# Two graph layers on eight cores: first degrees from transposed blocks, and phases of four tiles

## The chip, the cores and the metric

One Trainium2 chip, eight cores, each with its own part of the output and no exchange between them. The metric is the device time of the slowest core in microseconds. A core has TensorE (PE, matrix products into PSUM; PEld is its weight load), VectorE (DVE), ScalarE (ACT), GpSimd (POOL) and SyncE (SP, whose queue issues the transfers here).

## The reference

Two layers on a graph of 4096 nodes with 256 features in float32. Only the first one matters here:

```python
deg  = sum(adj, axis=1)
dinv = (deg + 1) ** -0.5
aug  = dinv[:, None] * (adj + eye) * dinv[None, :]
x    = layernorm(x + relu(aug @ x @ weight))
```

The second layer is an attention over the same `adj` with two gates, again with a residual and a layer norm. The adjacency matrix is 64 MB, and every core needs all of layer one, since its 512 output rows of layer two draw on all nodes.

## The kernel before

Each core rolls the nodes so that its own 512 rows come first. Nodes are cut into 32 tiles of 128 and into 8 chunks of 512 (the rows of the result). Layer one is the sum over source tiles t of adj[chunk, t] times (dinv * x @ weight)[t]. A **block** is the transposed part of `adj` for one chunk and a few tiles, 128 partitions by 512 columns per tile, and arrives in `raw`, six places of two tiles (512 KB) each. Each float32 operand is split into a high part, which ScalarE writes (`high`), and a low part, which VectorE writes (`low`); TensorE forms high-high, high-low and low-high products in `unit` (twelve of 512 columns for a unit of two tiles, both halves of the features). The blocks of the diagonal get the identity added by GpSimd (`diagonal`).

A tile can be used only when its `dinv` is known, which needs the sum of a whole row of `adj`. So the tiles are taken in **phases** (`PHASES`): eight phases of two tiles, two of four, a last one of eight. Within a phase all eight chunks are visited (`chunk_order`, chunks of the next phase first), each visit being a unit; VectorE then adds the chunk's PSUM banks to `agg` (`keep`). Banks alternate between `bank_l` and `bank_a`.

Degrees of the next phase's tiles are gathered while a phase runs, from two sides. The left part (columns of tiles already passed) comes from the blocks that have been loaded anyway: GpSimd adds them up tile by tile in `left_sum` (`deg_left`), for every unit that is `summed`, and TensorE turns the partition sums around with one-column products in `left_degrees`. The rest comes from pieces of 1024 columns of the plain matrix, loaded into four places (`pieces`) and summed by ScalarE (`row_sum`). `degrees` (VectorE) joins the two, `roots` (GpSimd) raises to -1/2, `stationary_high` (ScalarE) and `stationary_low` (VectorE) write the scaled stationary operands, and TensorE waits for `sta_ready` before it opens the phase. `AHEAD` = 3 sets how many units before the end of a phase this chain starts. For phases 0 and 1 the full row is loaded and there is no left part.

The projection x @ weight is made in units of kind Y (`y_batch`); those of phases 0 to 3 run at the start, the others within the phases. SP issues every transfer in one queue in the order of `phase_steps`: blocks and row pieces interleaved, a block's place being taken again when its low part and its sum are done (`load_block`). Every engine works its list strictly in order, and every list is written out by hand through these orders and semaphores. The second layer (units A and E, turns, scores) runs within the last phase. `SETUP` names the phase in which the score rows are prepared, for which VectorE first builds `a_rep`.

Of the kernel before, what the change touches and what calls it, by code (L numbers as in the profile page):

```python
# [39 lines left out]
PHASES = [(0, 2), (2, 4), (4, 6), (6, 8), (8, 10), (10, 12), (12, 14), (14, 16), (16, 20), (20, 24), (24, 32)]  # L40
# [18 lines left out]
def summed(k, i):  # L59

    return i >= FIRST_SUMMED and k < phase_of(RT * i + RT - 1)


def chunk_order(k):

    if k == LAST:
        return list(range(CHUNKS))
    return sorted(range(CHUNKS), key=lambda i: (i < FIRST_SUMMED or i not in chunks_of(k + 1), not summed(k, i), -i))


def groups(k):
    a, b = PHASES[k]
    return [(t, min(t + RT, b)) for t in range(a, b, RT)]


def row_pieces(k):

    a, b = PHASES[k]
    first = a * P if a >= FIRST_SUMMED * RT else 0
    return [(st, w, c, min(c + PIECE, N)) for st in range(a, b) for w, c in enumerate(range(first, N, PIECE))]  # L80
# [22 lines left out]

class Unit:
# [3 lines left out]
    def __init__(self, kind, k=None, i=None, g=None, c=None, b=None):  # L108
        self.kind, self.k, self.i, self.g, self.c, self.b = kind, k, i, g, c, b
        self.tiles = groups(k)[g] if kind == "L" else BATCHES[b][1:] if kind == "Y" else (RT * c, RT * c + RT)  # L110
        self.count = self.tiles[1] - self.tiles[0]
        self.width = self.count * (D if kind == "Y" else CHUNK)
        self.ends = kind == "L" and g == len(groups(k)) - 1
        self.diagonal = kind == "L" and self.tiles[0] // RT == i
        self.summed = kind == "L" and summed(k, i)


def plan():

    units = [Unit("Y", b=b) for k in range(EARLY_Y) for b in batches_of(k)]  # L120
    for k in range(LAST):
        of_phase = [Unit("L", k, i, g) for i in chunk_order(k) for g in range(len(groups(k)))]
        for m, b in enumerate(batches_of(k + 1) if k + 1 >= EARLY_Y else []):
            of_phase.insert(4 + 2 * m, Unit("Y", b=b))
        units += of_phase
# [14 lines left out]
    place = result = diagonals = sums = 0  # L140
    loads, holders = [0] * RAW, [None] * RAW
    part_place, part_holders = 0, [None] * PARTS
    for n, u in enumerate(units):
# [9 lines left out]
        if u.kind in "LA":  # L153
# [3 lines left out]
            u.before = [old for old in holders[mine] if old]  # L157
# [44 lines left out]
def phase_steps(k):  # L202
# [4 lines left out]
    room = len(units) - AHEAD  # L207
    for j, u in enumerate(units):
        steps.append(("unit", u))
        upto = min(len(rows), -(-len(rows) * (j + 1) // room))  # L210
        steps += [("row", r) for r in rows[done:upto]]
        done = upto
# [14 lines left out]
def two_layers(nc, x, xt, rows, blocks, own, w0, w_sa, w_sat, a_cols, w_gc, b_gc, w_sum, w_self, b_ab, eye, out):  # L227
    with ExitStack() as ctx:
# [9 lines left out]
        nodes = sb("nodes", [P, TILES, D])  # L238
        sta_hi = sb("sta_hi", [P, STA, D], F32R)
# [10 lines left out]
        left_row = deg_left[:, 2, :]  # L250
        first_gc = deg_left[:, 3, 0:D + 2]
# [15 lines left out]
        w0_sb = nodes[:, TILES - 2:TILES, :]  # L267
        w0_hi, w0_lo = sb("w0_hi", [P, H, D], F32R), sb("w0_lo", [P, H, D], F32R)
        eye_sb = sb("eye_sb", [P, P])
        ones = sb("ones", [P, P])  # L270
# [27 lines left out]

        raw_in = [sem(f"raw_in{b}") for b in range(RAW)]
# [15 lines left out]
        rep_ready, rows_ready, setup_done = sem("rep_ready"), sem("rows_ready"), sem("setup_done")  # L315
# [23 lines left out]
        def raw_loaded(eng, u):  # L339

            eng.wait_ge(raw_in[u.place], 16 * u.load)

        def source(u):
            if u.kind == "Y":
# [6 lines left out]
        def banks_of(u):  # L351
            if u.kind == "L":
                return {"l": bank_l, "a": bank_a, "e": bank_e}[u.bank]
            if u.kind == "Y" and u.n < START[0]:
                return [(bank_e + bank_t)[u.n]]
            return bank_a if u.kind == "A" else bank_e

        def sta_slot(u, t):
            return t % STA if u.kind == "L" else SLOT[u.c] + t % RT
# [5 lines left out]
        def _(sp):  # L365
# [7 lines left out]
            def load_xt(k):  # L373
                for b, (a, z, after) in enumerate(XT_LOADS):
                    if after == k:
                        if z > TILES - 4:
                            sp.wait_ge(rows_ready, 1)
                        sp.dma_start(nodes[:, a:z, :], xt[:, a:z, :]).then_inc(xt_in[b], 16)
# [7 lines left out]
            def load_block(u):  # L386
                for old in u.before:
# [11 lines left out]

            sp.dma_start(w0_sb, w0).then_inc(w0_in, 16)  # L400
            load_xt(-2)
            load_xt(-1)
            for r in row_pieces(0):
                load_row(r)
            for k in range(LAST + 1):
                for n, (what, step) in enumerate(phase_steps(k)):
                    if k == 0 and n == 1:
                        sp.dma_start(eye_sb[:], eye).then_inc(eye_in, 16)
                    if what == "unit" and step.n == START[k] + 2:
# [3 lines left out]
                    elif step.kind in "LA":  # L413
# [11 lines left out]
                if k == SETUP - 1:  # L425
                    for dst, src in consts:
# [9 lines left out]
        def _(pe):  # L436
# [19 lines left out]
            def unit(u):  # L456
# [36 lines left out]
                ins.then_inc(unit_used, 1)  # L493

            def left_degrees(k):

                a, b = PHASES[k]
                done = max(u.sums for u in UNITS if u.summed and u.i in chunks_of(k) and u.k < k)
                pe.wait_ge(sums_done, done)
                for t in range(a, b):  # L500
                    ins = pe.matmul(bank_t[0][:, t - a:t - a + 1], deg_left[:, t // RT - FIRST_SUMMED, (t % RT) * P:(t % RT + 1) * P],
                                    ones[:, 0:1], start=True, stop=True)
                ins.then_inc(left_done, 1)

# [41 lines left out]
            for u in UNITS[:START[0]]:  # L546
                y_batch(u)
            for k in range(LAST):
# [39 lines left out]
        def _(dve):  # L588
# [28 lines left out]
            def degrees(k):  # L617
                a, b = PHASES[k]
                dve.wait_ge(row_done, ROWS_UPTO[k])
                ins = dve.tensor_reduce(degp1[:, a:b], deg_parts[:, a:b, :], AX_X, ALU.add)  # L620
                if a >= FIRST_SUMMED * RT:
                    dve.drain()
                    dve.wait_ge(left_done, sum(PHASES[j][0] >= FIRST_SUMMED * RT for j in range(k + 1)))
# [3 lines left out]
            def stationary_low(k):  # L627
                a, b = PHASES[k]
                dve.wait_ge(stahi_ready, k + 1)
                for t in range(a, b):  # L630
                    ins = dve.scalar_tensor_tensor(out=sta_lo[:, t % STA, :], in0=nodes[:, t, :], scalar=dinv[:, t:t + 1],  # L631
                                                   in1=sta_hi[:, t % STA, :].bitcast(F32), op0=ALU.mult, op1=ALU.subtract)
# [55 lines left out]
            dve.memset(ones[:], 1.0)  # L688
# [5 lines left out]
            for u in UNITS[:START[0]]:  # L694
                low(u)
            for u in UNITS[:START[0]]:
                dve.wait_ge(unit_used, u.n + 1)
                dve.tensor_copy(nodes[:, u.tiles[0]:u.tiles[1], :].rearrange("p t d -> p (t d)"),
                                banks_of(u)[0][:, 0:u.width]).then_inc(y_kept, 1)
            degrees(0)  # L700
            low(UNITS[START[0]])
            stationary_low(0)
            for k in range(LAST):
                units = UNITS[START[k]:START[k + 1]]
                for u in units:
                    if u.n > START[0]:
# [130 lines left out]
        def _(act):  # L837
# [22 lines left out]
            def stationary_high(k):  # L860
# [3 lines left out]
                for t in range(a, b):  # L864
                    ins = act.activation(sta_hi[:, t % STA, :], nodes[:, t, :], ACT.Copy, scale=dinv[:, t:t + 1])  # L865
# [48 lines left out]
            for u in UNITS[:START[0]]:  # L914
                high(u)
            for r in row_pieces(0):
                row_sum(r)
            high(UNITS[START[0]])
            stationary_high(0)
            for k in range(LAST):  # L920
                for what, step in phase_steps(k):
                    if what == "row":
                        row_sum(step)
                    else:
                        if step.n > START[0]:
                            high(step)
                        if step.n >= START[k] + 2 and UNITS[step.n - 2].kind == "Y":
# [33 lines left out]
        def _(pool):  # L961
# [8 lines left out]
            def left_sum(u):  # L970
# [4 lines left out]
                if u.k == 0:  # L975
# [36 lines left out]

            roots(0)
            pool.wait_ge(eye_in, 16)
            for k in range(LAST):
                for u in UNITS[START[k]:START[k + 1]]:
                    for soon in UNITS[u.n + 1:u.n + 2]:
                        if soon.diagonal and soon.k < LAST:
# [70 lines left out]
```

## Time and profile before

| | us |
|---|---|
| median of three runs (577.25 to 578.67) | 577.44 |
| the profiled execution | 576.86 |
| its span, slowest core | 575.0 |
| TensorE busy | 502.9 (87%) |
| VectorE busy | 450.5 (78%) |
| ScalarE busy | 329.0 (57%) |
| GpSimd busy | 282.8 (49%) |
| bytes moved | 124.64 MB |

The time is the span plus 1.9 us around it. The busy shares are means over stages with different limits, so the profile is read by stretches: which engine is full in a stretch, and what the engine behind it waits for. "PEclk" is the clock that TensorE was granted, as a share of its full speed.

### The profile page before, as it was taken

Reading aid. Unit: us, or ns where it says so; the run is one execution under the profiler, and the core shown is the slowest. Engines: PE = TensorE matmul, PEld = TensorE weight load, DVE = VectorE, ACT = ScalarE, POOL = GpSimd, SP = SyncE. Lnnn points to the kernel's source line nnn. Section 1 sums busy time; section 2 is a strip of 40 time slices with the busy share of each in tenths; the row PEclk is TensorE's granted clock in tenths of the full one; section 3 lists DMA queues with packets and bytes.
Section 4 is the critical chain, followed back from the end, with each engine's and each line's share of the span. In section 5 each row is a group of like instructions: output and inputs, shape, how many; then the busy total and the mean of one; then the engine's idle time right before and its main releaser. Section 6 shows DMA issues by size and latency. Waiting matters only on the chain.

```text
span 575.0 us, 6695 instructions; the slowest of 8 cores (570.7 to 575.0 us)
## 1 busy us (share of the span) xinstructions
PE 502.9 (87%) x2282; PEld 412.6 (72%) x2282; DVE 450.5 (78%) x627; ACT 329.0 (57%) x443; POOL 282.8 (49%) x214
## 2 busy tenths in 40 slices
PE   5169787889898989979999999999899998989894
PEld 4147665667687877858888888888688777867683
DVE  3136979797889999898676577569999998898835
ACT  4655756564846749464564366256777394856601
POOL 0114989899999978295253410035340725417001
PEclk9778999999999999999999999999999999999798
DMA  8999996999899999977699487974253372320000
GB/s 217 244 299 334 278 308 174 324 311 318 228 332 261 299 310 271 326 236 253 221 248 338 104 304 258 319 268 156 74 220 134 123 246 79 141 74 1 0 2 36
DMA packets 30530, 124.64 MB, mean 217 GB/s; under 512 B 4000, under 2 KB 5536, under 8 KB 24864
## 3 DMA queue, kind: packets, MB, share of 16 engines
q1 hardware_dynamic: 30496, 124.21, 68.3%
q8 instruction: 18, 0.29, 0.2%
q14 instruction: 16, 0.13, 0.1%
HBM read 123.67 MB, written 0.52 MB: 216 GB/s over the span
## 4 chain that ended last, share of the span: by engine, by line
PE 30%; POOLq 22%; issue 19%; DVE 10%; POOL 9%; DMA 5%; ACT 4%; DVEq 1%; SPq 0%; ACTq 0%
PE bank_a L489 13%; PE bank_l L489 13%; POOLq L984 11%; POOLq L982 9%; POOL deg_left L997 5%; DVE part_lo L591 4%; DMA pieces<-in_rows 4%; DVE agg L605 2%; DVE sta_lo L631 2%; PE bank_e L517 2%; DMA raw<-in_blocks 1%; POOL dinv L989 1%; ACT part_hi L858 1%; PE bank_e L489 1%; ACT pieces L900 1%
## 5 line engine op out<-in xcount | busy, mean ns | idle before, releaser
L591 DVE TENSOR_TENSOR part_lo<-raw,part_hi 128x1024 fp32r<-128x1024 f32 (+1 forms) x104 | 184.4, 1773 | 55.3 <-ACT part_hi L858 54.7
L858 ACT ACTIVATE part_hi<-raw 128x1024 fp32r<-128x1024 f32 (+1 forms) x104 | 143.6, 1387 | 113.5 <-POOL raw L967 31.1
L980 POOL TENSOR_TENSOR deg_left<-deg_left,raw 128x512 f32<-128x512 f32 (+1 forms) x100 | 176.9, 1769 | 20.7 <-DMA raw<-in_blocks 7.0
L489 PE MATMUL bank_l<-part_hi,sta_hi 128*128 128x512 f32 x288 | 116.2, 404 | 26.2 <-ACT sta_hi L865 12.5
L489 PE MATMUL bank_a<-part_hi,sta_hi 128*128 128x512 f32 x272 | 108.3, 398 | 26.6 <-DVE agg L605 17.1
L489 PE MATMUL bank_l<-part_hi,sta_lo 128*128 128x512 f32 x288 | 114.0, 397 | 0.0
L489 PE MATMUL bank_l<-part_lo,sta_hi 128*128 128x512 f32 x288 | 114.0, 396 | 0.0
L489 PE MATMUL bank_a<-part_lo,sta_hi 128*128 128x512 f32 x272 | 106.6, 392 | 0.0
L489 PE MATMUL bank_a<-part_hi,sta_lo 128*128 128x512 f32 x272 | 106.5, 392 | 0.0
L843 ACT ACTIVATE pieces<-pieces 128x1024 f32<-128x1024 f32 (+3 forms) x80 | 77.7, 971 | 32.3 <-DMA pieces<-in_rows 31.6
L997 POOL TENSOR_TENSOR deg_left<-deg_left,nodes 128x256 f32<-128x256 f32 x32 | 35.8, 1149 | 101.5 <-ACT deg_left L882 101.5
L489 PEld LDWEIGHTS bank_l<-part_hi,sta_hi 128*128 128x128 f32 x288 | 55.0, 191 | 40.8 <-DVE part_lo L591 13.0
L489 PEld LDWEIGHTS bank_a<-part_hi,sta_hi 128*128 128x128 f32 x272 | 51.6, 190 | 42.9 <-issue 25.7
L489 PEld LDWEIGHTS bank_l<-part_hi,sta_lo 128*128 128x128 f32 x288 | 55.1, 191 | 12.2 <-DVE sta_lo L631 0.3
L489 PEld LDWEIGHTS bank_l<-part_lo,sta_hi 128*128 128x128 f32 x288 | 55.1, 192 | 11.4 <-DVE part_lo L591 0.6
L605 DVE TENSOR_TENSOR agg<-bank_l,agg 128x512 f32<-128x512 f32 x84 | 54.4, 682 | 9.2 <-PE bank_l L489 8.0
L489 PEld LDWEIGHTS bank_a<-part_hi,sta_lo 128*128 128x128 f32 x272 | 51.5, 189 | 11.0
L489 PEld LDWEIGHTS bank_a<-part_lo,sta_hi 128*128 128x128 f32 x272 | 51.6, 190 | 10.3
L605 DVE TENSOR_TENSOR agg<-bank_a,agg 128x512 f32<-128x512 f32 x74 | 47.9, 680 | 3.2 <-PE bank_a L489 3.2
L989 POOL TENSOR_TENSOR dinv<-degp,half 128x2 f32<-128x2 f32 (+2 forms) x11 | 14.8, 1344 | 70.7 <-DVE degp L624 43.9
L489 PE MATMUL bank_e<-part_hi,sta_hi 128*128 128x512 f32 x80 | 33.0, 413 | 4.1 <-DVE part_lo L591 4.1
L631 DVE SCALAR_TENSOR_TENSOR sta_lo<-nodes,dinv,sta_hi 128x256 fp32r<-128x256 f32 x32 | 31.3, 1031 | 4.0 <-ACT sta_hi L865 4.0
(114 smaller groups left out, 598.3 us busy)
## 6 DMA issues: line engine op xcount, KB each, us to landing
pieces<-in_rows SPq DMA_DIRECT2D x66, 512.0 KB, 9.8
raw<-in_blocks SPq DMA_DIRECT2D x64, 512.0 KB, 9.7
raw<-in_blocks SPq DMA_DIRECT2D x32, 1024.0 KB, 7.2
raw<-in_own SPq DMA_DIRECT2D x8, 1024.0 KB, 5.1
pieces<-in_rows SPq DMA_DIRECT2D x8, 256.0 KB, 8.9
nodes<-in_xt SPq DMA_DIRECT2D x4, 512.0 KB, 8.7
nodes<-in_x SPq DMA_DIRECT2D x2, 1024.0 KB, 9.0
nodes<-in_x SPq DMA_DIRECT2D x1, 2048.0 KB, 15.5
```

The lines of the kernel that those rows point to most:

```text
L489: ins = pe.matmul(banks[h][:], sta[:, s, h * P:(h + 1) * P], mov[:, cols], start=first and n == 0, stop=last and n == len(order) - 1)
L517: ins = pe.matmul(banks_of(u)[j // 2][:, (j % 2) * D:(j % 2 + 1) * D], sta[:, at], mov[:, h, :], start=h == 0 and m == 0, stop=h == H - 1 ...
L591: dve.tensor_tensor(part(part_lo, u), source(u), part(part_hi, u).bitcast(F32), ALU.subtract).then_inc(lo_ready, 1)
L605: dve.tensor_tensor(agg[:, u.i, h, :], banks[h][:], agg[:, u.i, h, :], ALU.add).then_inc(kept[h], 1)
L631: ins = dve.scalar_tensor_tensor(out=sta_lo[:, t % STA, :], in0=nodes[:, t, :], scalar=dinv[:, t:t + 1], in1=sta_hi[:, t % STA, :].bitcast ...
L843: act.activation(piece, piece, ACT.Copy, accum_out=deg_parts[:, st, w:w + 1]).then_inc(row_done, 1)
L858: act.activation(part(part_hi, u), source(u), ACT.Copy).then_inc(hi_ready, 1)
L980: ins = pool.tensor_tensor(to, p, q, ALU.add)
L982: pool.drain()
L984: pool.drain()
L989: pool.tensor_tensor(dinv[:, a:b], degp1[:, a:b], half[:, 0:b - a], ALU.pow).then_inc(dinv_ready, 1)
L997: pool.tensor_tensor(val[:, r, :], val[:, r, :], nodes[:, RT * c + r, :], ALU.add).then_inc(added, 1)
```

## The change

The first degrees no longer come from rows. All 32 tiles of chunk 0's transposed blocks are loaded at the start, in sixteen pieces of two tiles (`START_SUMS`), and summed: ten pieces by one-column products on TensorE (`start_degrees`, eight for a piece), six added up on VectorE first (`start_add`), whose sum TensorE takes in as an eleventh piece. Of these blocks, tiles 4 to 23 stay in SBUF (in parts of `nodes` and in space shared with the operands) until their phase uses them, so that chunk 0's units of phases 1 to 5 load nothing; tiles 24 to 31 are loaded again in the last phase. Phases have four tiles from the beginning, in units of two tiles. In phases 0 and 1 chunk k + 1 is summed by TensorE (`chunk_sum`, a product of ones with each high and low part), and ScalarE copies that row out of PSUM (`keep_chunk_row`). `SETUP` moves from phase 6 to 4, and the loads of xt move earlier.

```diff
-PHASES = [(0, 2), (2, 4), (4, 6), (6, 8), (8, 10), (10, 12), (12, 14), (14, 16), (16, 20), (20, 24), (24, 32)]
+PHASES = [(0, 4), (4, 8), (8, 12), (12, 16), (16, 20), (20, 24), (24, 32)]
 def summed(k, i):
-    return i >= FIRST_SUMMED and k < phase_of(RT * i + RT - 1)
+    return i >= FIRST_SUMMED and k < phase_of(RT * i + RT - 1) and not row_summed(k, i)
+def row_summed(k, i):
+    return k < ROW_SUMMED and i == k + 1
 def groups(k):
-    return [(t, min(t + RT, b)) for t in range(a, b, RT)]
+    step = RT if k == LAST else 2
+    return [(t, t + step) for t in range(a, b, step)]
-EARLY_Y = 4
-XT_LOADS = [(0, 2, -2), (2, 8, -1), (8, 12, 3), (12, 16, 5), (16, 20, 6), (20, 24, 8), (24, 32, 9)]
-SETUP = 6
+EARLY_Y = 2
+XT_LOADS = [(0, 4, -1), (4, 8, -1), (8, 12, 1), (12, 16, 2), (16, 20, 3), (20, 24, 4), (24, 32, 5)]
+XT_AT = 8
+SETUP = 4
+ROW_SUMMED = 2
+class Sum:
+    def __init__(self, n, tiles):
+        self.kind, self.n, self.tiles, self.count = "S", n, tiles, 2
+        self.stays = RT <= tiles[0] < 24
+        self.by_dve = n in (1, 3, 6, 8, 10, 12)
+START_SUMS = [Sum(n, (t, t + 2)) for n, t in enumerate([24, 26, 28, 30, 0, 2] + list(range(4, 24, 2)))]
 # SP: the start, and a block's place after a start piece
             sp.dma_start(w0_sb, w0).then_inc(w0_in, 16)
-            load_xt(-2)
             load_xt(-1)
-            for r in row_pieces(0):
-                load_row(r)
+            sp.dma_start(eye_sb[:], eye).then_inc(eye_in, 16)
+            for s in START_SUMS:
+                load_start(s)
+                for s in u.start_sums:
+                    sp.wait_ge(dve_summed if s.by_dve else pe_summed, s.done)
 # TensorE
+            def chunk_sum(u):
+                for t in range(u.count):
+                    for m, mov in enumerate((part(part_hi, u), part(part_lo, u))):
+                        ins = pe.matmul(bank_t[1][:], ones_r[:], mov[:, t * CHUNK:(t + 1) * CHUNK], ...)
+            def start_degrees(s):
+                for t in range(s.count):
+                    for r in range(RT):
+                        ins = pe.matmul((bank_l + bank_a)[r][:, 0:1], block[:, t * CHUNK + r * P:t * CHUNK + (r + 1) * P], ones[:, 0:1], ...)
+            for s in START_SUMS:
+                if s.n == len(START_SUMS) - 2:
+                    start_degrees_of_dve()
+                if not s.by_dve:
+                    start_degrees(s)
 # VectorE
             def degrees(k):
+                if k == 0:
+                    dve.wait_ge(pe_summed, sum(not s.by_dve for s in START_SUMS))
+                    for r in range(RT):
+                        ins = dve.tensor_copy(degp1[:, r:r + 1], (bank_l + bank_a)[r][:, 0:1])
 # ScalarE
+            def keep_chunk_row(k):
+                act.wait_ge(chunk_summed, 2 * (k + 1))
+                act.activation(chunk_row, bank_t[1][:], ACT.Copy).then_inc(chunk_kept, 1)
```

## Rows read from the trace of the kernel before

**Rows 1.** The page, forty equal slices of the span: busy tenths.

```profile
PE   5169787889898989979999999999899998989894
...
POOL 0114989899999978295253410035340725417001
...
DMA  8999996999899999977699487974253372320000
```

**Rows 2.** Timeline of TensorE: start, duration, operation, [idle before, releaser].

```profile
28.95 1.19 PE L489 MATMUL bank_l<-part_hi,sta_hi 128*128 128x512 f32 x2 [12.54 <-ACT sta_hi L865]
...
36.02 0.50 PE L489 MATMUL bank_a<-part_hi,sta_hi 128*128 128x512 f32 x1 [1.35 <-DVE part_lo L591]
...
42.97 0.76 PE L489 MATMUL bank_l<-part_hi,sta_hi 128*128 128x512 f32 x1 [3.92 <-DVE agg L603]
...
48.23 0.43 PE L489 MATMUL bank_a<-part_hi,sta_hi 128*128 128x512 f32 x1
...
256.52 0.77 PE L489 MATMUL bank_a<-part_hi,sta_hi 128*128 128x512 f32 x1 [4.12 <-DVE agg L605]
```

**Rows 3.** Chain of work that ended last, in order of time: start, us, what.

```profile
198.36 2.96 DVE nodes L716 x4
...
206.17 2.72 PE bank_a L489 x12
```

**Rows 4.** Windows, slowest core: busy us (count) by engine, clock, DMA share, GB/s.

```profile
0.00:10.00 10.00, 2.93 (x12) 2.63 (x12) 2.38 (x8) 3.79 (x6) 0.19 (x4) 1.00 0.75 176
...
20.00:30.00 10.00, 1.04 (x2) 0.50 (x2) 2.12 (x3) 5.30 (x9) 1.96 (x2) 0.55 0.99 249
...
45.00:50.00 5.00, 5.00 (x17) 3.93 (x16) 2.52 (x3) 3.43 (x6) 1.37 (x2) 0.67 0.99 384
```

**Rows 5.** Timeline of GpSimd: sums of blocks, one and two tiles.

```profile
51.81 1.29 POOL L980 TENSOR_TENSOR deg_left<-raw 128x512 f32<-128x512 f32 x1 [1.54 <-DMA raw<-in_blocks]
...
86.01 3.50 POOL L980 TENSOR_TENSOR deg_left<-deg_left,raw 128x512 f32<-128x512 f32 x2
```

**Rows 6.** Instructions by line and shape, 28 to 283 us: count | busy, mean ns | idle.

```profile
L980 POOL TENSOR_TENSOR deg_left<-deg_left,raw 128x512 f32<-128x512 f32 x86 | 155.5, 1808 | 14.2 <-issue 5.2 <-DMA raw<-in_blocks 2.4
L591 DVE TENSOR_TENSOR part_lo<-raw,part_hi 128x1024 fp32r<-128x1024 f32 x64 | 91.1, 1424 | 28.3 <-ACT part_hi L858 28.2
...
L605 DVE TENSOR_TENSOR agg<-bank_a,agg 128x512 f32<-128x512 f32 x60 | 38.8, 681 | 1.4 <-PE bank_a L489 1.4
```

**Rows 7.** Timeline of the SP queue: issue time, four block loads.

```profile
39.06 3.34 SPq L398 DMA_DIRECT2D raw<-in_blocks  x4
```

**Rows 8.** Timeline of TensorE: first and last of the 48 early projection products.

```profile
6.24 0.58 PE L517 MATMUL bank_e<-w_hi,part_hi 128*128 128x256 f32 x1 [6.24 <-DVE part_lo L591]
...
16.14 0.28 PE L517 MATMUL bank_t<-w_hi,part_lo 128*128 128x256 f32 x1
```

**Rows 9.** Timeline of TensorE: one-column products and the next instruction.

```profile
243.14 0.95 PE L501 MATMUL bank_t<-ones,deg_left 128*128 128x1 f32 x8
243.95 0.47 PE L489 MATMUL bank_l<-part_hi,sta_hi 128*128 128x512 f32 x1
```

**Rows 10.** Timelines of VectorE, GpSimd and ScalarE: from degrees to stationary operands.

```profile
26.22 0.16 DVE L620 TENSOR_REDUCE degp<-deg_parts 128x2 f32<-128x10 f32 x1 [9.07 <-ACT pieces L843]
...
244.37 1.02 POOL L989 TENSOR_TENSOR dinv<-degp,half 128x4 f32<-128x4 f32 x1 [7.91 <-DVE degp L624]
...
246.21 1.70 ACT L865 ACTIVATE sta_hi<-nodes,dinv 128x256 fp32r<-128x256 f32 x4
...
249.99 5.78 DVE L631 SCALAR_TENSOR_TENSOR sta_lo<-nodes,dinv,sta_hi 128x256 fp32r<-128x256 f32 x4
...
342.60 3.63 POOL L989 TENSOR_TENSOR dinv<-degp,half 128x8 f32<-128x8 f32 x1 [20.33 <-DVE degp L624]
...
350.05 3.25 DVE L631 SCALAR_TENSOR_TENSOR sta_lo<-nodes,dinv,sta_hi 128x256 fp32r<-128x256 f32 x8 [0.89 <-ACT sta_hi L865]
```

**Rows 11.** Windows of core 0, the same stretch as above.

```profile
45.00:50.00 5.00, 5.00 (x20) 3.90 (x19) 2.52 (x3) 3.74 (x6) 1.66 (x2) 0.84 1.00 365
```

More of the change, by code:

```diff
@@ L115, in __init__ @@
         self.summed = kind == "L" and summed(k, i)
+        self.row_summed = kind == "L" and row_summed(k, i)
+        self.stays = kind == "L" and i == 0 and RT <= self.tiles[0] < 24
 def plan():
@@ L152, in plan @@
         part_place += places
-        if u.kind in "LA":
+        if u.kind in "LA" and not u.stays:
             place += place % places
@@ L412, in _ @@
                         load_row(step)
[L413 removed]
+                    elif step.kind in "LA" and not step.stays and not (k == 0 and step.i == 0):
                         load_block(step)
@@ L495, in left_degrees @@
             def left_degrees(k):
                 a, b = PHASES[k]
-                done = max(u.sums for u in UNITS if u.summed and u.i in chunks_of(k) and u.k < k)
-                pe.wait_ge(sums_done, done)
-                for t in range(a, b):
-                    ins = pe.matmul(bank_t[0][:, t - a:t - a + 1], deg_left[:, t // RT - FIRST_SUMMED, (t % RT) * P:(t % RT + 1) * P],
-                                    ones[:, 0:1], start=True, stop=True)
-                ins.then_inc(left_done, 1)
+                done = max([u.sums for u in UNITS if u.summed and u.i in chunks_of(k) and u.k < k], default=None)
@@ new lines, in left_degrees @@
+                if done is not None:
+                    pe.wait_ge(sums_done, done)
+                if k <= ROW_SUMMED:
+                    pe.wait_ge(chunk_kept, k)
+                for t in range(a, b):
+                    i, cols = t // RT, slice((t % RT) * P, (t % RT + 1) * P)
+                    by_pool = any(u.summed and u.i == i for u in UNITS)
+                    by_pe = row_summed(k - 1, i)
+                    if by_pool:
+                        ins = pe.matmul(bank_t[0][:, t - a:t - a + 1], deg_left[:, i - FIRST_SUMMED, cols],
+                                        ones[:, 0:1], start=True, stop=not by_pe)
+                    if by_pe:
+                        ins = pe.matmul(bank_t[0][:, t - a:t - a + 1], chunk_row[:, cols], eye_sb[:, 0:1],
+                                        start=not by_pool, stop=True)
@@ L505, in y_batch, with start_degrees_of_dve @@
+            def start_degrees_of_dve():
+                pe.wait_ge(dve_summed, sum(s.by_dve for s in START_SUMS))
+                for t in range(2):
+                    for r in range(RT):
+                        pe.matmul((bank_l + bank_a)[r][:, 0:1], start_sum[:, t * CHUNK + r * P:t * CHUNK + (r + 1) * P], ones[:, 0:1],
+                                  start=False, stop=False)
             def y_batch(u):
```

164 lines of the change are left out of this document (124 added, 40 removed).

## Prediction

> **What bounds the kernel now.** I read the page's forty slices first: GpSimd is full from the fifth to the fourteenth, the DMA engines from the second to the seventeenth, and TensorE shows holes in that time; from the nineteenth on TensorE is full and GpSimd has time to spare [rows 1]. So whatever this change can win lies before about 257 us, where the four-tile phase (16, 20) begins, and the tail of 318 us is work that it leaves alone.
>
> Next, TensorE's timeline. Its first aggregation product starts at 28.95 us, after 12.5 us of idleness that ends with the first degrees, and phase (16, 20) starts at 256.52 [rows 2]. Between the two it stands still 15 times for over 0.5 us, 30.5 us in all; the first and the last of these gaps stand there [rows 2]. Two units also run at the lower clock level: the one from 42.97 to 48.23 takes 5.26 us [rows 2] where a unit of twelve products normally takes 2.72 [rows 3], and the first, from 28.95 to 34.7, is 3.0 us longer than that. The window 45 to 50 us shows the granted clock behind it, 0.67 [rows 4]: part of it at the lower of the two levels, 1.2 GHz, the rest at 2.4. Waste before 256.5 us: 30.5 + 2.5 + 3.0 = 36.0 us.
>
> What makes the gaps: a two-tile sum on GpSimd is two adds, 3.5 us and more, against 2.72 us for the unit on TensorE [rows 3, 5]. One add takes 1.29 us while VectorE is quiet and 1.81 in the mean of this stretch [rows 5, 6]. Six or seven of eight units per phase are summed, and a block's buffer is refilled only after its sum. The transfers are a second limit: with four block loads in flight (issued from 39.06 us, [rows 7]) the core drew 384 GB/s between 45 and 50 us, while in the stretch 20 to 30 us, mostly row pieces, it drew 249 [rows 4]. Rows cost about half as much again per byte as blocks.
>
> **The start, the largest cost.** Before, phase 0 needed 4.2 MB of rows, summed by ScalarE. Now it needs all of chunk 0: sixteen pieces of 524 KB, 8.39 MB, behind 1.38 MB of weights, two quarters of xt loads and the identity. At 176 GB/s, the rate of the first 10 us [rows 4], the 1.38 MB land at 7.9 us. The blocks at 384 GB/s take 21.8 us more, to 29.7; at 249 GB/s they would land at 41.6. I take 384, since it is the row with only blocks in flight, and keep the other end.
>
> TensorE has first the same 48 projection products, which now run from 6.24 to 16.4 us [rows 8]; the four-tile batch waits for twice the bytes and a wider split, so I put their end at 17. One piece is then eight one-column products. Four of these take 243.95 - 243.14 = 0.81 us [rows 9], a piece 1.62. Ten pieces and the sum that VectorE makes of its six are 11 x 1.62 = 17.8 us, to 34.8, later than the landing. VectorE's six adds cost 1.42 us or less each [rows 6] and lie beside this. Then four copies of 0.16, the power 1.02, four scalings 1.70 [rows 10] and about 1 us of hops (the whole chain before, from 26.22 to 28.95, had that much): 4.4 us. The first product starts at 39.2 instead of 28.95: **+10.3**. From below, a start held only by the landing would come at 29.7 + 1.6 + 4.4 = 35.7.
>
> **Work added to TensorE.** Chunk sums: in phases 0 and 1 eight products of 512 columns each, 16 x 0.227 [2.72/12, rows 3] = **+3.6**. Left degrees: 20 tile products instead of 16, four of 0.2 [rows 9], **+0.8**. The score products move from phase 6 to phase 4: the same work, so nothing in the end.
>
> **Work taken away.** GpSimd: 107 tile adds (7, 14, 14, 12, 12, 10, 10, 8, 12, 8 by phase) become 94 (18, 20, 20, 16, 12, 8). VectorE: four fewer accumulation rounds, 64 evictions of 0.68 = 43.6 us [rows 6]. DMA: 8.4 MB of rows leave and, net, 2.1 MB of blocks (tiles 24 to 31, loaded twice) and 0.8 MB of wider rows come. Per phase VectorE now needs 16 x 1.42 + 16 x 0.68 + 4 x 1.45 = 39.4 us [rows 6, 10] against TensorE's 43.5 and more, GpSimd at most 10 x (2 x 1.81 + 0.3) + 4 = 43 (0.3 of gaps per pair, 4 for diagonals and the power). TensorE becomes the bound of phases 0 to 3, and the 36.0 us of waste go: **-36.0**. What is late next is the joint between phases:
> - First units: stationary low parts come some 2 us after the high ones, and the clock may have to rise: 2.
> - Phase 1: from the left degrees TensorE has four units left, 10.9 us. The chain to the next operands was 244.37 to 255.77, 11.4 us, with GpSimd adding all the while (a low part 1.45 us, [rows 10]); with hops and an eviction of two halves 13.3. Gap 2.4.
> - Phase 2: phase 1 sums ten units in a row, 39 us, and can begin some 3 us in, when the refilled buffers land; with its diagonals GpSimd reaches the power at 47, the operands are there at 54.5, TensorE is done at 49.8. Gap 5.
> - Phase 3: GpSimd has caught up, low parts at 3.25/8 = 0.41 us [rows 10], chain under 10.9. Gap 1.
> - Phase 4: VectorE builds a_rep there now, 2.96 us [rows 3]. Gap 3.
> Together **+13.4**; bounds 4 and 24.
> - The last phase: eight tiles, 342.60 to 353.3 [rows 10] and 1.9 of hops and eviction, 12.6 us. Its lead was three four-tile units; with two-tile units it is 10.9. **+1.7**.
>
> Waits added: ScalarE's copy of the chunk sum waits for TensorE's fourth or so unit, with row sums and splits queued behind it; TensorE has two units, 5.4 us, in hand, so nothing, or one unit if not. SP waits for the sums of pieces 24 to 31 before chunk 1's blocks and for ScalarE before the fifth row piece; four row pieces and two blocks, 3 MB, are still fetched during the start, so DMA is idle for a few us at most and phase 0 has its first four units. The xt loads wait for splits that are two units old, and the constants likewise: nothing.
>
> **Sum.** 10.3 + 3.6 + 0.8 - 36.0 + 13.4 + 1.7 = -6.2. Against the profiled execution's own 576.86 us (span 575.0) that is 570.7; the median of the runs shown is 577.44, so the two bases differ by 0.6 us.
>
> **Rivals.**
> *The degree products run at the lower clock.* Before, the granted clock was 0.55 between 20 and 30 us, after TensorE fell idle [rows 2, 4]; a stretch of one-column products is in no row. At the ratio 5.26/2.72 = 1.93 a piece costs 3.13 us, eleven 34.4, the start is 55.8: +16.6, and some 2 us more for first units at that level. 570.7 + 18 = **588**, slower. It decides from 2.2 us per piece on, where the start comes at 45.5. For it: little is computed per product. Against: the products follow each other without a gap. Chance 0.25.
> The Trainium skill ("TensorE: Matmul & The Clock Gate", Part 1) calls the lower clock the default state, released by activity; dense products would by that keep 570.7. Its Part 4 adds that transposes do not count as busy in the same way; if one-column products are like them, this rival's 588 holds.
>
> *GpSimd stays the bound.* If its pairs take 4.5 us, as when VectorE collides with each, phases 1 and 2 each last 4 to 5 us longer: **580**. For: GpSimd's load is 43 of 47 to 50 us. Against: VectorE does a fifth less. Chance 0.15.
>
> *Chunk 0 comes at the rate of rows*, all cores loading at once: landing 41.6, start 47.6, +8.4: **579**. Against: in that window core 0 drew 365 GB/s at the same time [rows 11], so it was no quiet moment. Chance 0.1.
>
> *The forecast case*, 562 to 577 with the gaps and the start at their bounds: 0.5.
>
> **How the numbers follow.** The likeliest is 570.7, its own range 562 to 577. The range 561 to 587 adds the middle rivals and most of the first, and leaves out under 2 in 10. About 0.3% is what a measurement of this kernel can tell from no change: 575.7 to 579.2. The forecast case puts 0.46 below and 0.04 inside, partial forms of the first rival 0.05 below and 0.03 inside, the two middle rivals 0.07 inside and the rest above: faster 0.51, same 0.14, slower 0.35.
>
> **What would show it.** Right: first aggregation product near 39 us, the last piece landed by 31; one-column products at 0.1 us a record; phase (16, 20) starting near 246; few gaps inside phases, up to 5 us at their joints; a small gap before the last phase. Wrong: one-column products at 0.2 us and a clock of 0.5 before the first unit (first rival), GpSimd over 95% busy from 60 to 150 us with gaps inside phases (second), pieces landing until 41 us (third).

## The result and the profile after

The changed kernel takes 590.33 us (median of 4 runs, 589.03 to 591.43) against 578.06 for the kernel before beside it: a ratio of **1.0211** with a 95% interval of 1.0182 to 1.0239. It is slower by 12 us; 570.7 was forecast, and the time lies above the range of 561 to 587. Every time and ratio in this document is of fast executions, since in some others the cores of one die show a lower granted clock and take some per cent longer.

The slices of the page of the changed kernel, slowest core, span 586.7 us, to be read against [rows 1]:

```profile
PE   2997988899979999997999999999989999989794
...
POOL 0100377798889499567319101035330716318001
PEclk9755999899989999998999999999999999999798
DMA  8990999989589768793696737595152373320000
```

GpSimd is no longer full from the fifth slice on, and TensorE has fewer holes there, as was wanted. But the clock stands at half in the third and fourth slices, while TensorE is busy in nine tenths and more of the second and third. The fourth slice of the DMA row shows 0: everything waits for the first degrees.

TensorE's timeline at the start, the counterpart of the first row of [rows 2]:

```profile
18.70 0.50 PE L613 MATMUL bank_l<-ones_r,raw 128*128 128x1 f32 x4
...
21.29 0.58 PE L613 MATMUL bank_l<-ones_r,raw 128*128 128x1 f32 x4
21.74 0.58 PE L613 MATMUL bank_a<-ones_r,raw 128*128 128x1 f32 x4
...
23.54 0.99 PE L613 MATMUL bank_l<-ones_r,raw 128*128 128x1 f32 x4
24.40 0.99 PE L613 MATMUL bank_a<-ones_r,raw 128*128 128x1 f32 x4
...
51.70 0.99 PE L613 MATMUL bank_a<-ones_r,stay 128*128 128x1 f32 x4
56.07 1.19 PE L564 MATMUL bank_l<-part_hi,sta_hi 128*128 128x512 f32 x2 [3.37 <-ACT sta_hi L1017]
```

The degree products follow each other without a gap from 18.70 to 52.7 us. Until about 22.6 us four records take 0.45 (21.74 - 21.29), from then on 0.86 (24.40 - 23.54). A piece is eight products of two records (entries of the trace) each, so it costs 1.79 us and later 3.41. The first aggregation product starts at 56.07.

The windows of the same core (columns as in [rows 4]: length, busy time of PE, its weight loads, VectorE, ScalarE and GpSimd, granted clock, DMA share, GB/s):

```profile
10.00:20.00 10.00, 9.40 (x61) 9.40 (x61) 4.53 (x6) 0.55 (x1) 0.19 (x1) 1.00 1.01 342
20.00:30.00 10.00, 10.00 (x60) 10.00 (x60) 6.22 (x7) 2.11 (x2) 1.54 (x4) 0.63 1.02 320
30.00:40.00 10.00, 10.00 (x49) 10.00 (x48) 2.04 (x2) 0.00 (x0) 0.00 (x0) 0.50 1.01 315
40.00:50.00 10.00, 10.00 (x49) 10.00 (x49) 0.00 (x0) 0.00 (x0) 0.00 (x0) 0.50 0.39 127
```

From 30 to 50 us TensorE is busy 10.00 of 10.00 us and its granted clock is 0.50, the lower level of 1.2 GHz. (The 1.00 of the first of these windows is not to be trusted throughout: the projection's products of 256 columns follow at 0.21 us until 15.7 us and at 0.12 after that. At the very start the pace of the products is the better witness.) The transfers slow down only in the last of these windows, so for the last 10 us TensorE alone holds the start.

The joints between the four-tile phases, in TensorE's timeline (the gap stands in brackets):

```profile
111.32 0.76 PE L564 MATMUL bank_l<-part_hi,sta_hi 128*128 128x512 f32 x1 [2.32 <-DVE part_lo L717]
111.88 0.63 PE L564 MATMUL bank_l<-part_lo,sta_hi 128*128 128x512 f32 x1
112.30 0.63 PE L564 MATMUL bank_l<-part_hi,sta_lo 128*128 128x512 f32 x1
...
166.51 0.76 PE L564 MATMUL bank_l<-part_hi,sta_hi 128*128 128x512 f32 x1 [3.12 <-DVE part_lo L717]
...
267.42 0.47 PE L564 MATMUL bank_l<-part_hi,sta_hi 128*128 128x512 f32 x1 [3.00 <-issue]
```

The gaps ahead of phases 1, 2 and 4 are 2.32, 3.12 and 3.00 us; phase 3 has one of 1.25. After those of 2.32 and 3.12, and from 1 us behind that of 3.00, the products follow at 0.42 us (112.30 - 111.88) instead of 0.23 for some 3 us: they run at the lower level too.

The spans differ by 586.7 - 575.0 = 11.7 us. Cut at the first aggregation product and at phase (16, 20):

| stretch | before | after | difference | forecast |
|---|---|---|---|---|
| span's start to the first aggregation product | 28.95 | 56.07 | +27.1 | +10.3 |
| from there to phase (16, 20) | 227.57 | 211.35 | -16.2 | -18.2 |
| phase (16, 20) to the end | 318.5 | 319.3 | +0.8 | +1.7 |

Two of the three terms came within 2 us of the forecast. The first missed by 16.8.

### The profile page after: what moved, and what is told of

Same layout as the page of the kernel before. It is cut to its first block, busy times and chain, and to the rows that moved or that the text cites. A ratio compares the mean times of both kernels' runs of the same rounds, so it can differ in the third digit from the quotient of the medians.

```text
span 586.7 us, 6969 instructions; the slowest of 8 cores (578.8 to 586.7 us)
## 1 busy us (share of the span) xinstructions
PE 538.1 (92%) x2482; PEld 450.4 (77%) x2482; DVE 431.9 (74%) x577; ACT 311.9 (53%) x425; POOL 259.1 (44%) x197
## 4 chain that ended last, share of the span: by engine, by line
PE 47%; issue 16%; POOLq 12%; POOL 8%; DVE 8%; DMA 3%; ACT 3%; DVEq 1%; SPq 0%; ACTq 0%
PE bank_a L564 18%; PE bank_l L564 18%; POOLq L1140 6%; POOL deg_left L1153 5%; POOLq L1138 5%; PE bank_e L637 3%; DVE part_lo L717 3%; PE bank_a L613 3%; PE bank_l L613 3%; DMA raw<-in_blocks 2%; DVE agg L731 2%; DVE sta_lo L761 2%; DMA nodes<-in_xt 1%; PE bank_e L564 1%; ACT pieces L1052 1%
## 5 line engine op out<-in xcount | busy, mean ns | idle before, releaser
L717 DVE TENSOR_TENSOR part_lo<-raw,part_hi 128x1024 fp32r<-128x1024 f32 (+1 forms) x110 | 179.1, 1651 | 51.7 <-ACT part_hi L1010 51.1
L1010 ACT ACTIVATE part_hi<-raw 128x1024 fp32r<-128x1024 f32 (+1 forms) x110 | 134.8, 1243 | 90.1 <-POOL raw L1123 36.1
L1136 POOL TENSOR_TENSOR deg_left<-deg_left,raw 128x512 f32<-128x512 f32 x88 | 147.6, 1677 | 26.2 <-DMA raw<-in_blocks 14.5
L564 PE MATMUL bank_a<-part_hi,sta_hi 128*128 128x512 f32 x272 | 106.9, 393 | 7.4 <-DVE part_lo L717 7.4
L995 ACT ACTIVATE pieces<-pieces 128x1024 f32<-128x1024 f32 (+1 forms) x64 | 62.0, 969 | 11.8 <-DMA pieces<-in_rows 11.8
L1145 POOL TENSOR_TENSOR dinv<-degp,half 128x4 f32<-128x4 f32 (+1 forms) x7 | 11.4, 1631 | 107.1 <-DVE degp L754 75.8
L1123 POOL TENSOR_TENSOR raw<-raw,eye_sb 128x128 f32<-128x128 f32 x32 | 30.2, 966 | 24.2 <-DMA raw<-in_blocks 22.8
L731 DVE TENSOR_TENSOR agg<-bank_l,agg 128x512 f32<-128x512 f32 x52 | 33.7, 682 | 8.7 <-PE bank_l L564 8.0
L1017 ACT ACTIVATE sta_hi<-nodes,dinv 128x256 fp32r<-128x256 f32 x32 | 13.6, 498 | 47.9 <-POOL dinv L1145 47.9
```

Of the source, the lines that this page charges most:

```text
L564: ins = pe.matmul(banks[h][:], sta[:, s, h * P:(h + 1) * P], mov[:, cols], start=first and n == 0, stop=last and n == len(order) - 1)
L717: dve.tensor_tensor(part(part_lo, u), source(u), part(part_hi, u).bitcast(F32), ALU.subtract).then_inc(lo_ready, 1)
L731: dve.tensor_tensor(agg[:, u.i, h, :], banks[h][:], agg[:, u.i, h, :], ALU.add).then_inc(kept[h], 1)
L995: act.activation(piece, piece, ACT.Copy, accum_out=deg_parts[:, st, w:w + 1]).then_inc(row_done, 1)
L1010: act.activation(part(part_hi, u), source(u), ACT.Copy).then_inc(hi_ready, 1)
L1123: ins = pool.tensor_tensor(square, square, eye_sb[:], ALU.add)
```

## The experiments

**Is it the clock, and is the narrow product its cause?** The degree products of the changed kernel with 128 columns of ones instead of one; they compute the same sum 128 times.

```diff
-ins = pe.matmul((bank_l + bank_a)[r][:, 0:1], block[...], ones[:, 0:1],
+ins = pe.matmul((bank_l + bank_a)[r][:, 0:P], block[...], ones[:],
```

> Only the width of the degree products at the start changes: the moving operand is all 128 columns of ones instead of one (the first column of the result is used as before). Clock theory: TensorE's clock falls because one-column products compute next to nothing; with 128 columns it stays at its upper level, a record takes 0.11 to 0.12 us instead of 0.213, eleven pieces take about 21 us instead of 34, the first aggregation product comes near 43 us instead of 56.1, and the time is about 577.5. Rival, weight loading (a record is bound by the load of its float32 weights, whatever the clock): records stay at 0.21 and the time at 590. Rival, landing (the start waits for the pieces anyway): records get short but the first product stays past 50 us.

Measured: 582.73 us, ratio to before 1.0047 (1.0029 to 1.0064). The records behave as the clock theory says; the time of about 577.5 that was expected with it was not reached. Its TensorE timeline and one of its windows:

```profile
17.16 0.61 PE L613 MATMUL bank_a<-ones_r,raw 128*128 128x128 f32 x4
17.61 0.61 PE L613 MATMUL bank_l<-ones_r,raw 128*128 128x128 f32 x4
...
33.62 0.71 PE L613 MATMUL bank_l<-ones_r,stay 128*128 128x128 f32 x4 [1.05 <-DMA stay<-in_blocks]
...
44.40 1.19 PE L564 MATMUL bank_l<-part_hi,sta_hi 128*128 128x512 f32 x2 [3.37 <-ACT sta_hi L1017]
```

```profile
30.00:40.00 10.00, 8.43 (x73) 8.24 (x74) 1.48 (x2) 0.00 (x0) 0.00 (x0) 1.00 0.99 315
```

The two kernels ran beside different chips' runs of the kernel before, so their ratios are compared. With nothing changed but the columns the granted clock stays at 1.00 through the degree products, although TensorE is now less busy (8.43 of 10), since it waits for landings. The waits are not what keeps it up: from 16.72 to 24.0 us the wide products too follow each other without a gap, and their pace stays at 0.112 us a record, while the narrow ones had slowed 3.9 us after their start. A record of 128 columns takes 0.112 us (17.61 - 17.16 over four), as much as one of a single column at that level, so the extra columns are free. The first aggregation product starts 11.7 us earlier, and the ratio to before falls by 1.6%; 1.6 us are lost again up to phase (16, 20), where the gap ahead of phase 2 grows to 4.17. This shows the cause of the greater part of the loss. It also shows that the change is no gain even with the clock kept up.

**Fewer products instead of faster ones.** VectorE sums eleven of the sixteen pieces, TensorE five and VectorE's sum.

```diff
-self.by_dve = n in (1, 3, 6, 8, 10, 12)
+self.by_dve = n not in (0, 2, 4, 5, 15)
```

> VectorE adds eleven pieces instead of six; TensorE turns five pieces and the sum. Clock theory: the clock still falls, records stay at 0.213 us, but there are 6 x 3.4 = 20 us of them instead of 37; VectorE's adds at 1.23 us keep up with the pieces, so the end is the last landing at about 35 us and two pieces of 3.4 us: first aggregation product near 46 us, time about 580. Landing rival: no change, 590. If VectorE's chain of eleven adds is the new end, the first product comes past 50 us and the time is 585 or more.

Measured: 585.89 us, ratio 1.0114 (1.0086 to 1.0142). It misses the 580 that the clock theory gave by about 6 us. TensorE's timeline:

```profile
27.11 0.99 PE L613 MATMUL bank_a<-ones_r,raw 128*128 128x1 f32 x4
37.12 1.02 PE L622 MATMUL bank_l<-ones_r,agg 128*128 128x1 f32 x4 [9.01 <-DVE agg L833]
...
47.48 0.77 PE L564 MATMUL bank_l<-part_hi,sta_hi 128*128 128x512 f32 x1 [3.37 <-ACT sta_hi L1017]
```

TensorE waits 9 us for VectorE's last add, which waits for the landing, and then still has two pieces' worth to do, at 0.99 us for four records: the lower level again. The start is 47.48, 8.6 us earlier than in the changed kernel and 1.5 later than expected. The rest of the miss stands behind the start: phase (16, 20) begins 214.3 us after it instead of 211.35, with a gap of 5.10 ahead of phase 2, and from there to the end it takes 1.9 us more.

**The chunk sums taken back.** GpSimd sums chunks 1 and 2 again.

```diff
-ROW_SUMMED = 2
+ROW_SUMMED = 0
```

> Undoes one part: chunks 1 and 2 of the first two phases are summed by GpSimd again, not by TensorE. If TensorE is the bound of these phases, as the prediction has it, its 16 products of 0.227 us go: 3.6 us faster, 586.7, less what GpSimd's seven more adds (12 us) give back at the joints. If GpSimd is still the bound there, 590 to 596.

Measured: 596.57 us, ratio 1.0303 (1.0276 to 1.0329), 0.9% or 5.3 us more than the changed kernel by the ratios, although sixteen products of 3.6 us in all are gone. Its joints in TensorE's timeline:

```profile
114.43 0.76 PE L564 MATMUL bank_l<-part_hi,sta_hi 128*128 128x512 f32 x1 [4.36 <-DVE part_lo L717]
...
170.30 0.71 PE L564 MATMUL bank_l<-part_hi,sta_hi 128*128 128x512 f32 x1 [5.08 <-DVE part_lo L717]
```

Each of these joints is 2 us longer than in the changed kernel. So GpSimd's sums set the joints ahead of phases 1 and 2, and TensorE's chunk sums pay.

**Half of GpSimd's sums left out.** In every left sum the first half of the adds is skipped, so half of the left degrees is missing.

```diff
+                terms = terms[len(terms) // 2:]
```

> Leaves out half of GpSimd's adds of the left degrees, one tile of each unit (so the degrees are too small). If GpSimd still bounds phases 0 to 3, the time falls by 10 us or more, to 580. If TensorE bounds them and GpSimd only costs at the joints, the four gaps there (2.3, 3.1, 1.3 and 3.0 us) shrink and the time falls by 3 to 6 us, to 584 to 587. The start stays at 56 us either way.

Measured: 580.72 us, ratio 1.0019 (1.0003 to 1.0034). That is 1.9% or 11 us under the changed kernel by the ratios, and 8 us between the two profiled executions, though the first aggregation product still starts at 55.68. The joints in its TensorE timeline:

```profile
111.55 0.47 PE L564 MATMUL bank_l<-part_hi,sta_hi 128*128 128x512 f32 x1 [1.26 <-issue]
...
162.48 0.47 PE L564 MATMUL bank_l<-part_hi,sta_hi 128*128 128x512 f32 x1 [0.56 <-issue]
...
210.86 0.47 PE L564 MATMUL bank_l<-part_hi,sta_hi 128*128 128x512 f32 x1 [0.74 <-issue]
...
260.47 0.47 PE L564 MATMUL bank_l<-part_hi,sta_hi 128*128 128x512 f32 x1 [1.96 <-issue]
```

TensorE takes 204.8 us from the first aggregation product to phase (16, 20) instead of 211.35. The four joints shrink from 9.7 to 4.5 us, and no lower level follows them, which is worth some 3 us more. The gaps inside phases do not shrink (2.3 us before, 4.0 now), and phase 0 lasts 55.9 us where it lasted 55.3. In the changed kernel GpSimd had time to spare between 60 and 150 us (65.21 of 90):

```profile
60.00:150.00 90.00, 84.50 (x374) 68.63 (x373) 61.91 (x60) 58.36 (x87) 65.21 (x41) 0.98 0.96 303
```

So GpSimd costs at the joints and not throughout the phases: of the two expectations the second has the place right, though the time falls by more than its 3 to 6 us. One thing is not separated: with half the adds VectorE's low parts take 1.39 us in the mean instead of 1.57, so a part of the gain may be VectorE's.

**What made the gaps of the kernel before?** The same cut there, and a kernel before that loads and sums only half the columns of each row piece (so half of the first degrees is missing).

```diff
+                terms = terms[len(terms) // 2:]
```

> The kernel before with half of the adds of GpSimd's left sums left out (so half of the left degrees is missing). It asks what made the 30.5 us of gaps that the prediction meant to win back. If GpSimd's sums made them, its 107 adds become about 54 and most of the gaps go: 550 to 560 us against 578 to 580. If the transfers made them, the same bytes still have to come and the time stays above 572. In the changed kernel the same cut gave 9.6 us (590.3 to 580.7).

```diff
-sp.dma_start(pieces[:, n % PIECES, 0:c1 - c0], rows[..., c0:c1])
+sp.dma_start(pieces[:, n % PIECES, 0:(c1 - c0) // 2], rows[..., c0:(c0 + c1) // 2])
```

> The kernel before with only half the columns of each row piece loaded and summed (so half of the first degrees is missing). This takes 2.1 MB of the 4.2 MB ahead of the start and half of all later row pieces, and half of ScalarE's row sums; GpSimd's sums stay. If GpSimd's sums made the gaps, only the start comes earlier, by some 6 us at most: 572 to 576. If the transfers made them, the gaps shrink too: 555 to 565.

Measured: 566.64 us, ratio 0.9777 (0.9761 to 0.9793), and 564.47 us, ratio 0.9753 (0.9727 to 0.9778). Neither theory holds alone. The first aggregation product and phase (16, 20) in TensorE's timeline, first with half the sums, then with half the rows:

```profile
31.35 1.19 PE L489 MATMUL bank_l<-part_hi,sta_hi 128*128 128x512 f32 x2 [13.02 <-ACT sta_hi L865]
...
247.43 0.47 PE L489 MATMUL bank_a<-part_hi,sta_hi 128*128 128x512 f32 x1 [2.07 <-DVE agg L605]
```

```profile
24.33 1.19 PE L489 MATMUL bank_l<-part_hi,sta_hi 128*128 128x512 f32 x2 [7.05 <-ACT sta_hi L865]
...
245.87 0.47 PE L489 MATMUL bank_a<-part_hi,sta_hi 128*128 128x512 f32 x1 [4.12 <-DVE agg L605]
```

The stretch between the two takes 216.1 and 221.5 us, against 227.57 in the kernel before, and its gaps of over 0.5 us sum to 17.9 and 18.8, against 30.6. The window from 100 to 150 us of the slowest core, for the kernel before, then with half the sums, then with half the rows:

```profile
100.00:150.00 50.00, 41.16 (x186) 32.89 (x185) 41.73 (x51) 29.44 (x42) 44.71 (x31) 1.00 0.94 300
```

```profile
100.00:150.00 50.00, 44.92 (x199) 36.66 (x199) 44.45 (x53) 32.83 (x48) 24.16 (x20) 0.97 1.00 318
```

```profile
100.00:150.00 50.00, 43.84 (x179) 35.14 (x179) 41.41 (x51) 24.65 (x45) 45.91 (x32) 0.90 0.73 228
```

With half the sums GpSimd falls from 44.71 to 24.16 us of 50, the transfers go to full (share 1.00, 318 GB/s), and TensorE's busy time grows by 3.8 us. With half the rows GpSimd stays at 45.91, the transfers fall to 228 GB/s, and TensorE's busy time grows by 2.7; but that is no more work, since its clock is 0.90 there and it does 179 products where it did 186. What the rows cost shows over the whole stretch: 6.0 us, and some 4.6 us from the earlier start (24.33 against 28.95). So the adds and the rows each make a part of the gaps. The second cut also halves ScalarE's row sums (1.05 to 0.62 us a piece), and no run separates these from the transfers.

**A third chunk summed by TensorE,** on top of the wide products.

```diff
-ROW_SUMMED = 2
+ROW_SUMMED = 3
```

> The changed kernel with 128-column degree products (582.7 us) and with TensorE summing a chunk in the first three phases instead of two: eight more products of 512 columns, +1.8 us on TensorE, four fewer adds of GpSimd in phase 2. If GpSimd's pairs still set the end of the phases before 257 us, this gives what the two chunk sums gave, about 3 us each net: 579 to 580. If only the hops of the joint are left (the gap before phase 3 is already 1.25 us), it costs its products: 584 to 585.

Measured: 580.56 us, ratio 1.0007 (0.9991 to 1.0023). The gap ahead of phase 2 of the kernel with wide products falls from 4.17 to 1.57 us. So here too a chunk sum moved off GpSimd shortens the joint, and the change with these two edits is level with the kernel before.

**A shorter start.** On top of that, the second quarter of the xt loads and its projection move into phase 0, and VectorE takes a seventh piece:

```diff
-EARLY_Y = 2
+EARLY_Y = 1
-XT_LOADS = [(0, 4, -1), (4, 8, -1), ...
+XT_LOADS = [(0, 4, -1), (4, 8, 0), ...
-self.by_dve = n in (1, 3, 6, 8, 10, 12)
+self.by_dve = n in (1, 3, 6, 8, 10, 12, 13)
-if s.n == len(START_SUMS) - 2:
+if s.n == len(START_SUMS) - 1:
     start_degrees_of_dve()
```

> The kernel of the three chunk sums with wide degree products, and a shorter start: VectorE takes a seventh piece, its sum goes in ahead of the last piece, and the second quarter of the xt loads with its projection moves from the start into phase 0. If the start is held by the landing of the bytes, 0.5 MB less ahead of the pieces gives 1.5 us and the seventh piece 0.5: 2 us under the kernel of three chunk sums, 577.5 to 578.5 and so no slower than the kernel before. If it is held by TensorE's products, only the 0.5 us come.

Measured: 580.56 us, ratio 1.0021 (0.9998 to 1.0044): nothing won. TensorE's timeline:

```profile
31.19 0.61 PE L613 MATMUL bank_a<-ones_r,nodes 128*128 128x128 f32 x4
34.90 1.23 PE L613 MATMUL bank_l<-ones_r,stay 128*128 128x128 f32 x4 [3.10 <-DMA stay<-in_blocks]
35.92 1.06 PE L613 MATMUL bank_a<-ones_r,stay 128*128 128x128 f32 x4
36.77 1.06 PE L613 MATMUL bank_l<-ones_r,stay 128*128 128x128 f32 x4
...
46.63 0.70 PE L564 MATMUL bank_l<-part_hi,sta_hi 128*128 128x512 f32 x2 [3.37 <-ACT sta_hi L1015]
```

Relieved of a piece, TensorE waits 3.10 us for a landing, and the 128-column records that follow take 0.21 us (36.77 - 35.92 over four), just what one-column records take at the lower level. The same kernel with VectorE back at six pieces:

> The changed kernel with 128-column degree products, three chunk sums, and the second quarter of xt with its projection moved from the start into phase 0; VectorE takes six pieces as in the change (the version with seven had TensorE idle for 3.1 us at 31.8 us, and the record pitch after it was that of the lower clock). If that idleness was what cost the earlier version its gain, the start comes at 42 to 43 us and the time is 578 to 579; if the landing sets it, it stays at 580.5.

Measured: 579.16 us, ratio 0.9992 (0.998 to 1.0004). The start of its profiled execution is 44.85, no earlier than with the projection in place (44.59). TensorE's timeline:

```profile
30.48 0.71 PE L613 MATMUL bank_l<-ones_r,nodes 128*128 128x128 f32 x4 [1.90 <-DMA nodes<-in_blocks]
31.02 0.61 PE L613 MATMUL bank_a<-ones_r,nodes 128*128 128x128 f32 x4
31.47 0.70 PE L613 MATMUL bank_l<-ones_r,nodes 128*128 128x128 f32 x4
31.96 1.07 PE L613 MATMUL bank_a<-ones_r,nodes 128*128 128x128 f32 x4
```

Here too the products drop to the lower level for some 3 us, behind waits of 0.70, 0.91 and 1.90 us. So the two kernels do not settle whether landing or products held the start; that stays open.

**One part of the change alone in the kernel before.** TensorE sums chunk 1 in phases 0 and 1 and chunk 2 in phases 2 and 3 of the two-tile kernel (shortened; ScalarE copies the row out as in the change):

```diff
+def row_summed(k, i):
+    return k < ROW_SUMMED and i == k // 2 + 1
+ROW_SUMMED = 4
+                if u.row_summed:
+                    ins = chunk_sum(u)
                 ins.then_inc(unit_used, 1)
```

> The kernel before with only one part of the change: TensorE sums chunk 1 in phases 0 and 1 and chunk 2 in phases 2 and 3 (16 products of 512 columns, +3.6 us on TensorE) instead of GpSimd (eight of its 107 adds). If a GpSimd add is worth the same wherever it stands, 13.6 us for about 54 adds, the eight are worth 2.0 us and the kernel comes 1 to 2 us later than before. If the adds ahead of a joint are worth more, as the two chunk sums of the changed kernel were (about 3 us each, net), it comes 4 to 7 us earlier, 573 to 576 us.

Then three chunks (ROW_SUMMED = 6), and one (ROW_SUMMED = 2):

> The same with chunk 3 in phases 4 and 5 too: 24 products, +5.4 us on TensorE, twelve adds fewer on GpSimd. In these phases the kernel before has few gaps (150 to 200 us: one of 1.6 us), so the third chunk sum should win less than it costs: 1 to 2 us over the kernel with two.

> The kernel before with TensorE summing chunk 1 alone, in phases 0 and 1 (8 products, +1.8 us on TensorE, four adds of GpSimd fewer). With chunks 1 and 2 the kernel came to 0.9959 of the kernel before (-2.4 us), with chunk 3 as well to 0.9989. If the first two phases, where most of the gaps stand, win most of it, this gives 0.994 to 0.996; if each chunk wins the same, half of it, 0.998.

Measured: with two chunks 577.09 us, ratio **0.9959** (0.9944 to 0.9973); with three 578.96, 0.9989 (0.9972 to 1.0006); with one 579.60, 0.9993 (0.9978 to 1.0008). The version with two beats both kernels, by 2.4 us against the one before. It falls between its two expectations. GpSimd's adds are not eight fewer but seven (107 become 100), as in the changed kernel (101 and 94). They are worth 2.4 + 3.6 = 6.0 us, more than the mean add (13.6 us for the 50 left out, so 1.9 for seven) and less than the seven of the changed kernel (5.3 + 3.6 = 8.9). The third chunk costs its products, as expected. With one chunk alone the interval takes in no change. The traces, one execution of each kernel, point to why: with one chunk TensorE's gaps of over 0.5 us up to phase (16, 20) sum to 28.7 us, against 30.6 before, so 1.9 us are won for 1.8 of products; with two they sum to 24.8, so 5.8 are won for 3.6. By this it is the second chunk's adds that pay. For three chunks this count (22.7) would give more than the runs show, so it is not the whole account.

## Why the prediction was wrong

The step that failed is the first term of the sum, **the start**, and in it the price of a piece, 0.81 us for four products and 1.62 for eight, with the end of all eleven pieces at 34.8. That price came from a row in which eight records stand between aggregation products [rows 9]. Here the records stand alone, each takes 0.11 us until 22.6 us and 0.21 from then on, and the products end at 52.7.

The rival named for this came true: piece 3.13 us forecast and 3.41 measured, start 55.8 and 56.07, time 588 and 590.3. It was held at 0.25, on the argument "the products follow each other without a gap". That they did, and the clock fell all the same. That 55.8 comes so near is partly luck: the products began 1.7 us later than forecast (18.70 against 17), the first pieces ran at the upper level, and the hops were 1.0 us shorter. The stated range ended at 587, a microsecond under this rival's own 588. The 128-column run shows that the narrow products are the cause, since only the columns differ there.

The Trainium skill ("TensorE: Matmul & The Clock Gate", Part 1) calls the lower clock the default state, released by activity. I took the products' density for that activity, and the window of 30 to 40 us, busy 10.00 at a clock of 0.50, contradicts this reading. Part 4 of the same page of the Trainium skill says that transposes do not count as busy in the same way; the trace agrees if one-column products are like them, which no run here tests.

By parts of the start, with the wide run as the measure of what is left at the upper level (44.40 against 39.2 forecast):

- The projections were to end at 17; the degree products of the wide run start at 16.72 (in the changed kernel at 18.70). Right to within 2 us.
- A piece costs 16 x 0.112 = 1.79, not 1.62: 11 x 0.17 = 1.9 us.
- Landing: I took 384 GB/s, from 5 us of one core, and kept 249 as the other end. The windows show 342, 320 and 315. TensorE waited 1.16, 1.16 and 1.05 us for pieces and about 1 us in shorter waits: 4.5. The third rival, at 249 GB/s, was too slow a rate. The Trainium skill ("HBM Reference", Specifications (TRN2)) puts a core's share at about 358 GB/s when both cores of a domain load; the windows, at 315 to 342, lie 4 to 12% under it.
- The hops from the last product to the first aggregation took 3.37, not 4.4: 1.0 less.

39.2 + 1.9 + 4.5 - 1.0 = 44.6. So the start was 5 us too cheap at the upper level and 11.7 us more at the lower one.

**The chunk sums and left degrees,** +4.4: not disproved; taking the sums back loses 5.3 us net.

**The waits put at nothing:** one was not small. The prediction had the transfers idle "for a few us at most" at the start. SP's waits up to 60 us in the changed kernel:

```profile
SPq L433 <- ACT pieces L995: 27.9, 3, 27.0
```

SP stood for 27.0 us in one piece, since ScalarE reads the first row piece only behind the stationary operands, at 55.83. The transfers ran dry with it (127 GB/s from 40 to 50 us, 15 from 50 to 60). What that costs phase 0 no run shows.

**The waste of 36.0 us:** TensorE's stretch to phase (16, 20) shrank by 16.2 where 18.2 was forecast, so the size held. "TensorE becomes the bound of phases 0 to 3" holds inside the phases, where only 2.3 us of gaps over 0.5 us are left. At the joints GpSimd still decides (half its adds: 1.9% faster; its chunk sums given back: 0.9% slower). The sign named for the second rival, GpSimd over 95% busy from 60 to 150 us with gaps inside the phases, did not come: it was busy 72%. A reading behind this term was loose: the add of 1.29 us [rows 5] does not stand beside a quiet VectorE, which copied out of PSUM from 51.27 to 52.5 us.

**The joints:** 2.4, 5, 1 and 3 forecast; 2.32, 3.12, 1.25 and 3.00 measured. What lay between them was not forecast: two more gaps of 1.2 us in phase 0, and products at the lower level after three of the joints. That they hang on GpSimd's adds, as the chain that I gave has it, is borne out from both sides: without the chunk sums the first two are 4.36 and 5.08, with half the adds 1.26 and 0.56.

**The tail:** +1.7 forecast, +0.8 measured; the gap before the last phase is 1.03 us.

The breakeven of the first rival, a start at 45.5, was also a little high: the wide run starts at 44.40 and is 0.5% slower than the kernel before. Its stretch to phase (16, 20) takes 213.0 us against 209.4 forecast.

## What to carry to other kernels

Before moving a reduction onto TensorE as a long run of its own, ask at which clock level that run goes: a price taken from a few such products between large ones is the price at the level which the large ones hold. Where the products are narrow, widening them can be free, as from 1 to 128 columns here, and is quickly tried. When a change has several parts, time each alone; here the one that was timed alone, TensorE's chunk sums, wins 0.4% in the kernel before, while the start that came with the others costs, even with wide products, about as much as they save.

## What the runs showed of the hardware that was not expected

- One-column float32 products back to back: the granted clock went from 1.00 to 0.50 with TensorE busy in all of the window. 128-column products in their place: 1.00, with TensorE busy in 8.43 of 10 us.
- A record takes 0.112 us at the upper level and 0.21 at the lower, with 1 column as with 128.
- TensorE's waits of 2.32, 3.12 and 3.00 us at the joints, and of 3.10 at the start of the version with seven pieces, were followed by products at the lower level; a wait of 3.08 us in the kernel before, ahead of 63.70 us, was not (products at 0.23 us). The length of the wait alone does not decide it in these runs.
- Chunk 0's blocks came at 315 to 342 GB/s on a core while all eight loaded, between the 249 and 384 of the kernel before [rows 4].
